# Two-layer attention: which queue issues the sixteen band copies of a tile

## The diff under test

SP's `spread` issues the copies of all four source bands of a chunk; ACT's `spread` and its calls are gone. SP's order of work is otherwise the same: `spread(n)`, then `load_adj(n + 2)`, with row loads and stores after some tiles.

```diff
@@ SP
             def spread(n):
-
                 if n >= SLOTS:
                     sp.wait_ge(tile_turned, n - SLOTS + 1)
                 for i in range(CHUNKS):
                     sp.wait_ge(combined, n * CHUNKS + i + 1)
-                    for b in range(2):
+                    for b in range(BANDS):
                         sp.dma_start(band(bands, i)[:, n % SLOTS, b], band(mix, b)[:, n % SLOTS, i * BANK:(i + 1) * BANK])\
                             .then_inc(banded[n % SLOTS], DMA)
@@ ACT
-            def spread(n):
-                if n >= SLOTS:
-                    act.wait_ge(tile_turned, n - SLOTS + 1)
-                for i in range(CHUNKS):
-                    act.wait_ge(combined, n * CHUNKS + i + 1)
-                    for b in range(2, BANDS):
-                        act.dma_start(band(bands, i)[:, n % SLOTS, b], band(mix, b)[:, n % SLOTS, i * BANK:(i + 1) * BANK])\
-                            .then_inc(banded[n % SLOTS], DMA)
...
             for t in range(LAG, TILES - 1):
...
                 quarter(0, t)
                 softmax(t)
-                spread(t)
             quarter(0, TILES - 1)
             split_x1(0)
             softmax(TILES - 1)
             quarter(0, TILES)
-            spread(TILES - 1)
             split_x1(1)
...
                 if t >= LAG:
                     quarter(1, t)
                 softmax(TILES + t)
-                spread(TILES + t)
```

More of the change, by code:

```diff
@@ L434, in _ @@
             keep_v(0, 1, first_pair)
-            spread(0)
             keep_v(0, 2, second_pair)
@@ L439, in _ @@
             keep_r(2, second_pair)
-            spread(1)
             softmax(2)
@@ L443, in _ @@
             turn_to_nat(1)
-            spread(2)
             softmax(3)
@@ L447, in _ @@
             keep_row_const(1)
-            spread(3)
             keep_v(0, 4, second_pair)
@@ L452, in _ @@
             keep_v(0, 5, second_pair)
-            spread(4)
             keep_v(0, 6, first_pair)
```

## What the kernel has to compute

```python
def _layer(x, cooccur, wq, bq, wk, bk, wv, bv, scale):
    q = x @ wq.T + bq
    k = x @ wk.T + bk
    v = x @ wv.T + bv
    att = jax.nn.softmax(jnp.einsum('ac,bc->ab', q, k) * scale, axis=-1)
    att = att + cooccur
    return jax.nn.relu(att @ v)

h = _layer(x, cooccur, wq0, bq0, wk0, bk0, wv0, bv0, scale) + (x @ wres.T + bres)
h = _layer(h, cooccur, wq1, bq1, wk1, bk1, wv1, bv1, scale) + h
out = _layernorm(x + h)
```

## Where the time went without the edit

| what | value |
|---|---|
| median of three runs | 516.8 us (515.81 to 518.18) |
| the profiled execution's own time / its span | 514.01 us / 512.2 us |
| TensorE matmul busy | 451.1 us (88%) |
| VectorE busy | 375.1 us (73%) |
| ACT busy / GpSimd busy | 178.3 us (35%) / 184.0 us (36%) |
| SP's queue waiting for the band copies of a tile before it loads adj | 69.5 us in 30 waits |
| ACT's high-part copies, idle before them, put down to "issue" | 81.1 us in 12 waits |
| TensorE idle before mix matmuls | 19.3 us, 12.6 of it ended by ACT's high-part copy |
| TensorE idle before score matmuls | 18.0 us, ended by ACT's exponential |

### One profiled run, no edit

The page is one execution under the profiler, slowest core; times in us unless marked ns, Lnnn a source line. Parts: engine busy times, 40 slices in busy tenths (PEclk is TensorE's granted clock), DMA queues, the critical chain, the costliest instruction groups (busy, mean ns, idle before and its releaser), DMA issues. The chain is left out here.

```text
span 512.2 us, 6141 instructions
## 1 busy us (share of the span) xinstructions
PE 451.1 (88%) x1996; PEld 363.7 (71%) x1996; DVE 375.1 (73%) x629; ACT 178.3 (35%) x277; POOL 184.0 (36%) x153
## 2 busy tenths in 40 slices
PE   6989869899899999997998865889999999996890
PEld 6778668687687877665887754668787878774770
DVE  2558776885888788889237997768789889994534
ACT  2633323434333433355423221343324343331420
POOL 1022002633434333493413220334253635453441
PEclk9999879999999999999899978799999999997996
DMA  8937776676778677864001887777787766776013
GB/s 216 218 65 182 171 184 150 150 168 149 176 178 189 147 181 171 190 148 104 0 1 41 186 184 165 171 189 182 168 177 185 176 161 182 179 166 162 3 37 87
DMA packets 42656, 76.01 MB, mean 148 GB/s; under 512 B 11968, under 2 KB 22080, under 8 KB 38528
## 3 DMA queue, kind: packets, MB, share of 16 engines
q1 hardware_dynamic: 29408, 58.23, 49.1%
q10 hardware_dynamic: 13120, 17.13, 14.4%
q0 software_dynamic: 96, 0.26, 0.4%
HBM read 39.92 MB, written 2.10 MB: 82 GB/s over the span
## 5 line engine op out<-in xcount | busy, mean ns | idle before, releaser
L274 POOL TENSOR_TENSOR ring<-turned,ring 128x512 fp32r<-128x512 f32 x112 | 150.3, 1370 | 196.2 <-ACT ring L389 196.2
L873 PE MATMUL psum<-ring,v_hl 128*128 128x512 f32 x768 | 191.2, 403 | 19.3 <-ACT ring L389 12.6
L853 PE MATMUL psum<-x_hl,q_hl 128*128 128x512 f32 x768 | 189.2, 404 | 18.0 <-ACT probs L395 18.0
L873 PEld LDWEIGHTS psum<-ring,v_hl 128*128 128x128 f32 x768 | 143.6, 192 | 63.8 <-POOL ring L274 14.2
L853 PEld LDWEIGHTS psum<-x_hl,q_hl 128*128 128x128 f32 x768 | 149.6, 196 | 51.8 <-issue 19.9
L389 ACT ACTIVATE ring<-turned 128x512 fp32r<-128x512 f32 x128 | 72.3, 623 | 152.9 <-issue 81.1
L591 DVE SCALAR_TENSOR_TENSOR mix<-probs,inv_sum,mix 128x512 f32<-128x512 f32 x128 | 111.7, 933 | 1.1
L395 ACT ACTIVATE probs<-psum,exp_bias 128x2048 f32<-128x2048 f32 x32 | 63.0, 1968 | 79.1 <-DVE exp_bias L578 79.1
L610 DVE STREAM_TRANSPOSE turned<-bands 128x512 f32<-128x512 f32 x128 | 79.4, 676 | 6.8 <-issue 6.8
L568 DVE TENSOR_REDUCE chunk_max<-psum 128x1 f32<-128x512 f32 x128 | 79.8, 672 | 5.5 <-PE psum L853 5.4
L269 POOL TENSOR_TENSOR v_hl<-y,v_hl 128x512 fp32r<-128x512 f32 x16 | 22.9, 1444 | 114.2 <-ACT v_hl L377 114.2
(11 more groups left out here) (57 smaller groups left out, 159.9 us busy)
## 6 DMA issues: line engine op xcount, KB each, us to landing
mix<-adj SPq DMA_DIRECT2D x128, 256.0 KB, 4.6
bands<-mix SPq DMA_DIRECT2D x256, 64.0 KB, 2.3
bands<-mix ACTq DMA_DIRECT2D x256, 64.0 KB, 2.4
turned<-x_columns SPq DMA_DIRECT2D x8, 256.0 KB, 7.2
y<-x_rows SPq DMA_DIRECT2D x32, 64.0 KB, 2.0
out<-y SPq DMA_DIRECT2D x32, 64.0 KB, 1.7
turned<-wq0T SPq DMA_DIRECT2D x1, 256.0 KB, 3.2
turned<-wk0T ACTq DMA_DIRECT2D x1, 256.0 KB, 3.4
```

What stands on the lines that cost most here:

```text
L274: pool.tensor_tensor(ring_block(jj, 1), turned_block(jj), ring_block(jj, 0).bitcast(F32), ALU.subtract).then_inc(pool_lo, 1)
L853: ins = nc.tensor.matmul(psum[:, c, :], q_hl[:, gg % 2, a, jc, t * P:(t + 1) * P], x_hl[:, b, jc, c * BANK:(c + 1) * BANK], start=(i == 0 ...
L873: ins = nc.tensor.matmul(z_ps[:, cc, :], v_hl[:, a, j, cc * P:(cc + 1) * P], ring[:, jj % RING, b], start=(j == 0 and b == 0 and a == 0), ...
```

## Expected

It took TensorE to pace the steady stretch, about 12 us a tile, with SP's cycle as long as a tile. From 516.8 us, minus 3 gained, plus 7 at the end and 1 between layers: 522 us, range 512 to 539.

## On the chip

Run time went up by 10.0%.

The changed kernel takes 567.95 us (median of four, 564.54 to 570.44) against 516.3 us before, a ratio of 1.100 with a 95% interval of 1.092 to 1.108: 51.7 us slower.

What follows compares the result with a forecast made beforehand.

Steps and rivals of the forecast that it cites:

- SP's cycle: SP's queue, per tile: sixteen issues 8.3 us, landing 2.3 us and adj loads 1.71 us make 12.3 us, as long as a tile.
- The price of a lone issue: SP's queue: a band copy issued with no second queue issuing beside it costs 0.52 us, 8.3 us a tile.
- the 2.3 us put in: SP's queue, each tile: the wait for the band copies to land takes 2.3 us.
- hides some 3 us of lateness: Steady stretch: transposes run one tile behind, which hides some 3 us of late band copies, so the stretch barely moves.
- The high case: SP's queue: an issue costs 0.62 us, giving a 14 us cycle and about 540 us; no separate chance given.
- The gain: Over the kernel: ACT, no longer held by issues, starts high-part copies earlier, cutting TensorE's waits; 3 us back.
- The forecast of the tail: Kernel's end: the last tile's copies land near 478 us, its transpose having started at 471.17 us before; costs 7 us.
- The 1 us put down for the place where the layers meet: Layer change: sixteen issues on SP cost perhaps 1 us there.

## Afterwards

### Why the prediction was wrong

The main cause of the measured outcome is that SP's queue becomes the pacemaker. With all sixteen band copies, one tile costs SP 10.0 us of issues, 1.4 us of waiting for the last landing and 1.7 us of adj loads, 13.3 us with the gaps, in a kernel whose tiles followed each other every 12.5 us in layer one and 12.2 us in layer two. The numbers that show it: with eight copies on SP the kernel took 516.3 us (514.8 us where it was compared with twelve and fourteen), with twelve 511.8 us, with fourteen 533.7 us, with sixteen 568.0 us, and with sixteen but the adj loads given to ACT 542.9 us.

Point by point:

- It was right that the outcome turns on whether SP's cycle fits into a tile, and right in the direction.
- The price of a lone issue was mis-sized. It was estimated at 0.52 us, on the thought that an issue is cheaper when no second queue issues at the same time. Measured: sixteen in 10.0 us, 0.63 us each, the same as the 0.62 us in company. The error is 16 x 0.11 = 1.7 us a tile, and it alone turned "as long as a tile" (12.3 us) into more than a tile, although the wait for the landing was 1.4 us, 0.9 us shorter than the 2.3 us put in: the cycle measured 13.3 us.
- The step that failed most is that running the transposes one tile behind "hides some 3 us of lateness, so the steady stretch barely moves". Slack of one tile hides a late tile once. The prediction put the steady stretch at nothing, though its own 12.3 us stood against starts that follow each other by about 12 us. A cycle longer than the tile adds its excess at every tile: layer one grew by 16.7 us and layer two's issues by 36.2 us.
- The high case, 0.62 us an issue and "about 540 us", had the true price and still came out 28 us low. The 540 us doesn't follow from its own cycle: 14 us against about 12 us is 2 us a tile, some 60 us over thirty tiles. Measured, the cycle was shorter (13.3 us), and stores and row loads came on top, since a full queue has no idle time in which they can go. The stretch with stores and row loads took 23.2 us from issue to issue, and the cycle after it 13.3 us; in the kernel before the same stretch took 18.5 us and the next cycle 8.7 us, so that it caught up. SP's waits for the combine in the ordinary tiles fell from 86.4 us to 5.8 us.
- The gain (3 us in the steady stretch from a free ACT) did not come. TensorE's idle time before the mix matmuls was 19.3 us and stayed at 19.6 us, and that before the score matmuls grew from 18.0 to 37.4 us. The free ACT even brought a cost that the prediction did not name: GpSimd's low parts moved beside VectorE's combine, whose mean went from 933 to 1151 ns. Holding ACT until the combine was done undid that (861 ns) and changed nothing while SP was full (568.7 us), but it was worth 17.3 us once the adj loads were off SP (542.9 to 525.6 us).
- The forecast of the tail (the last landing near 478 us, 7 us in the open) was the right place but the wrong size: the last transpose began at 519.7 us, 48.5 us later than before, since the lateness of the whole kernel had piled up there. The 1 us put down for the place where the layers meet was right: 54.1 us from issue to issue for 53.1 us.

The Trainium skill, "DMA: Bandwidth & Descriptors", section "Issuing engines are not separate DMA queues", says that starting DMAs from several engines saves only the sequencer's time, which is usually small next to the transfer. In this kernel the copies land after 2.5 us and their issue takes 0.63 us, so it is small for one; sixteen a tile make it the limit, and the measurement decides.

### What to carry to other kernels

Treat the queue that issues DMAs as an engine: add up its issues, the waits that it makes on landings and its other loads for one period of the kernel, and compare the sum with the period. Well below it, moving issues is free (twelve copies on SP, 10.8 us of work in a mean period of 12.2 to 12.5 us: 511.8 us against 514.8). Close below it, it already costs where periods are uneven (fourteen copies, 12.0 us: 533.7 us), since the queue can't catch up after a long one. Above it every tile pays the excess, and the odd stores and loads are paid on top (sixteen copies, 13.3 us: 568.0 us). Before freeing an engine early, look at what it releases and beside what that will then run.

### What was unexpected of the hardware

- An issue of a 64 KB copy of 32 partitions took SP the same time alone as beside ACT's queue: 0.63 us (10.0 us for sixteen) against 0.62 us (4.97 us for eight, where SP had no wait in between). The rows of x, also 64 KB, took 0.46 us each (3.71 us for eight).
- A combine with two SBUF inputs, 0.69 us alone, took 1.46 us on average (5.85 us for four) beside GpSimd's subtractions, and those rose from 1.26 to 1.66 us each (5.04 and 6.64 us for four).
- The copies landed later where ACT issued the adj loads: the median was 2.5 us with the adj loads on SP and 3.5 us with them on ACT's queue (3.7 us with ACT held too). Why was not tried.
